# Gating embedding gathers by VectorE's products, with an even plan and a re-ordered opening, in a DLRM tower

### What is the reference?

```python
e = jnp.stack([tbl_0[ids[:, 0]], ..., tbl_39[ids[:, 39]]], axis=1)   # 2048 x 40 x 32
iidx, jidx = jnp.triu_indices(40, k=1)                               # 780 pairs
z = jnp.einsum('bpd,pde,bpe->bp', e[:, iidx], bilinear_matrices, e[:, jidx])
h = jnp.concatenate([z, dense_ctx], axis=1)                          # 780 + 16
h = jnp.maximum(h @ W_top1 + b_top1, 0.0)                            # 512
h = jnp.maximum(h @ W_top2 + b_top2, 0.0)                            # 256
y = h @ W_top3
```

### What was edited?

Six things are changed. A gather's gate after the opening counts DVE's products (`s_prod`) in place of PE's pairs of banks (`s_y`), with the same number. The plan spaces gathers so that every later wave lands 2.5 steps before its turn (3.0 before), at most 0.43 steps apart, and is not set back to step 0 at block 1. Block 0's waves from the fifth on are gated one wave earlier. On PE, the second hot wave of the opening waits once for the last part of its table and then goes by place and not by part. On ACT, the cast of the third wave's first part goes before the saves of the hot waves. On DVE, one-hot matrices and table remainders are interleaved anew, every second wait among the first one-hots is left out, and the ids for later blocks and the fifth remainder are made before the first products.

```diff
--- before.py
+++ after.py
@@ -196,7 +196,7 @@
 
 LANDED, PER_STEP = 10, 2.4
 
-GATHER_EVERY, LANDS_IN = 0.43, 3.0
+GATHER_EVERY, LANDS_IN = 0.43, 2.5
 FREE_WAVES = 3
 
 IDS_AT = [1, 1, 2, 2]
@@ -357,22 +357,21 @@
     waves = [(n, j) for n in range(NB) for j in range(len(cold(n)))]
     turned = {("turn", n, j): 0.0 for n, j in waves}
     turned.update({what: float(s) for s, step in enumerate(ITEMS) for what in step if what[0] == "turn"})
+    last = [sum(BT * len(cold(a)[b]) for a, b in waves[:k + 1]) for k in range(len(waves))]
     at, t = [], 0.0
     for k, (n, j) in enumerate(waves):
-        if (n, j) == (1, 0):
-            t = 0.0
         count = BT * len(cold(n)[j])
         for i in range(count):
             if n == 0 and j < FREE_WAVES:
                 t = -2.0
             elif n == 0:
-                a, b = [turned["turn", 0, j - d] if j - d >= FREE_WAVES - 1 else -1.0 for d in (2, 1)]
+                a, b = [turned["turn", 0, j - d] if j - d >= FREE_WAVES - 1 else -1.0 for d in (3, 2)]
                 t = a + (b - a) * i / count if a >= 0 else -1.0
             else:
-                free = turned[("turn", *waves[k - RING])]
-                t = max(t + GATHER_EVERY, free + 0.5)
+                every = min((turned["turn", *waves[m]] - LANDS_IN - t) / (last[m] - len(at)) for m in range(k, len(waves)))
+                t = max(t + min(every, GATHER_EVERY), turned["turn", *waves[k - RING]] + 0.5)
             at.append(t)
-        assert n == 0 and at[-1] < turned["turn", n, j] or at[-1] + LANDS_IN <= turned["turn", n, j], (n, j, at[-1], turned["turn", n, j])
+        assert n == 0 and t < turned["turn", n, j] or t + LANDS_IN <= turned["turn", n, j] + 0.01, (n, j, t, turned["turn", n, j])
     return at
 
 
@@ -609,7 +608,7 @@
                         m = n * BT + t
                         start = starts[first + BT * i + t]
                         if start >= 0:
-                            pool.wait_ge(s_y, int(2 * start) + 1)
+                            pool.wait_ge(s_prod, int(2 * start) + 1)
                         elif start == -1.0:
                             pool.wait_ge(s_used, sum(PLACES[h[2]] for h in HEAD if h[0] == "hot"))
                         pool.indirect_dma_start(
@@ -667,19 +666,29 @@
 
             def look_up_first(i):
                 at = PASS["hot", 0, i]
-                for part in range(3):
-                    pe.wait_ge(s_cast, casts.index((i, part)) + 1)
+
+                def place(t, part):
+                    v = hot_slot(0, i, t)
+                    if part == 0:
+                        pe.wait_ge(s_hot, v + 1)
+                    for q, f in enumerate(HOT[i]):
+                        c = TAB_AT[f] + t * D
+                        last = pe.matmul(stage(at)[D * q:D * (q + 1), :], parts[:, part, c:c + D], one[:, v, q, :],
+                                         start=t == 0 and part == 0, stop=t == PLACES[i] - 1 and part == 2,
+                                         skip_group_check=True)
+                    if part == 2:
+                        last.then_inc(s_used, 1)
+
+                if i == 0:
+                    for part in range(3):
+                        pe.wait_ge(s_cast, casts.index((i, part)) + 1)
+                        for t in range(PLACES[i]):
+                            place(t, part)
+                else:
+                    pe.wait_ge(s_cast, casts.index((i, 2)) + 1)
                     for t in range(PLACES[i]):
-                        v = hot_slot(0, i, t)
-                        if part == 0:
-                            pe.wait_ge(s_hot, v + 1)
-                        for q, f in enumerate(HOT[i]):
-                            c = TAB_AT[f] + t * D
-                            last = pe.matmul(stage(at)[D * q:D * (q + 1), :], parts[:, part, c:c + D], one[:, v, q, :],
-                                             start=t == 0 and part == 0, stop=t == PLACES[i] - 1 and part == 2,
-                                             skip_group_check=True)
-                        if part == 2:
-                            last.then_inc(s_used, 1)
+                        for part in range(3):
+                            place(t, part)
 
             def look_up(n, i, half):
                 at = PASS["hot", n, i]
@@ -895,12 +904,12 @@
             for i, part in casts[4:6]:
                 cast(i, part)
             save_cols(*HEAD[1])
+            cast(*casts[6])
             for what in HEAD[2:]:
                 save_cols(*what)
             for k in MIXED:
                 if k // PAIR == 0:
                     mix(0, k)
-            cast(*casts[6])
             for n in range(NB):
                 for w in range(NS):
                     pn, pw = (n, w - 1) if w > 0 else (n - 1, NS - 1)
@@ -946,7 +955,7 @@
                 n, i, t = hot_place(v)
                 if v >= HOT_RING:
                     dve.wait_ge(s_used, v - HOT_RING + 1)
-                elif v > 0:
+                elif v > 0 and v % 2 == 0:
                     dve.wait_ge(s_hot, v)
                 if n == 0 and t == 0:
                     dve.wait_ge(s_spread, i + 1)
@@ -994,27 +1003,27 @@
             dve.wait_ge(s_idx, DMA)
             ids_fp16()
             dve.wait_ge(s_count, len(count))
-            for v in range(10):
+            for v in range(5):
                 one_hot(v)
             rest(*rests[0])
-            one_hot(10)
+            one_hot(5)
             rest(*rests[1])
-            one_hot(11)
+            one_hot(6)
+            one_hot(7)
             rest(*rests[2])
-            one_hot(12)
-            one_hot(13)
+            one_hot(8)
+            one_hot(9)
             rest(*rests[3])
-            one_hot(14)
-            one_hot(15)
+            for v in range(10, FIRST_SLOTS):
+                one_hot(v)
+            dve.wait_ge(s_rest_idx, DMA)
+            ids_fp32()
+            rest(*rests[4])
             for n in range(NB):
                 for w in range(NS):
                     for h in range(2):
                         products(n, w, h)
                     if (n, w) == (0, 0):
-                        dve.wait_ge(s_rest_idx, DMA)
-                        ids_fp32()
-                        rest(*rests[4])
-                    if (n, w) == (0, 1):
                         rest(*rests[5])
                     for v in [v for v, s in enumerate(HOT_AT) if s == n * NS + w]:
                         one_hot(v)
```

### Where does the old version spend its time?

One profiled execution on the slowest core, in us unless ns is written; L12 is line 12 of the kernel. 1 busy time (PEld: TensorE's weight loads), 2 busy tenths in 40 slices (PEclk: granted clock), 3 DMA queues, 4 the chain that ended last, 5 costly groups with the idle time before them and its releaser, 6 DMA issues.

```text
span 679.5 us, 24807 instructions
## 1 busy us (share of the span) xinstructions
PE 649.4 (96%) x11178; PEld 390.5 (57%) x11178; DVE 552.5 (81%) x661; ACT 179.8 (26%) x438; POOL 471.9 (69%) x502
## 2 busy tenths in 40 slices
PE   6598999999999999999999999999999899999998
PEld 5455555556655565556655566556655456555556
DVE  6687999789999999878997889877997586778870
ACT  5522214112151114311332113411151112421012
POOL 7677777777777777777777777777777777776000
PEclk9889999999999999999999999999999799999999
DMA  5232425100020000200020000200010000000000
GB/s 143 57 86 53 118 79 163 23 15 15 16 63 16 15 16 15 62 17 15 15 63 15 16 16 16 62 15 15 16 18 15 15 16 15 16 16 16 2 2 0
DMA packets 28290, 23.19 MB, mean 34 GB/s; under 512 B 11753, under 2 KB 24473, under 8 KB 28185
## 3 DMA queue, kind: packets, MB, share of 16 engines
q0 software_dynamic: 15616, 8.03, 7.0%
q1 hardware_dynamic: 11954, 13.08, 6.4%
q10 hardware_dynamic: 616, 0.51, 0.3%
HBM read 21.53 MB, written 0.05 MB: 32 GB/s over the span
## 4 chain that ended last, share of the span: by engine, by line
PE 83%; DVE 7%; POOL 3%; issue 3%; ACT 2%; DMA 2%; ACTq 1%; POOLq 0%; DVEq 0%
PE Y L723 28%; PE ZH L742 26%; PE ZH L768 16%; PE ZH L697 6%; POOL rows L615 3%; DVE one L957 3%; PE ZH L660 3%; DVE prod L988 3%; DMA rows<-tbl,idx 2%; PE Y L777 1%; ACT xcols L846 1%; PE Y L678 1%; DVE tab L943 1%; PE Y L786 1%; ACTq L518 1%
## 5 line engine op out<-in xcount | busy, mean ns | idle before, releaser
L615 POOL DMA_INDIRECT rows<-tbl,idx x488 | 470.4, 964 | 154.1 <-issue 128.1
L988 DVE TENSOR_TENSOR prod<-Y,xcols 128x1024 f32<-128x1024 f32 x336 | 395.1, 1218 | 83.9 <-PE Y L723 81.9
L723 PE MATMUL Y<-xcols,mats 32*128 32x256 f32 (+1 forms) x3712 | 235.5, 399 | 3.5 <-ACT xcols L846 3.4
L742 PE MATMUL ZH<-prod,sel 128*32 128x256 f32 x3200 | 220.2, 387 | 1.2 <-ACT h L876 0.9
L723 PEld LDWEIGHTS Y<-xcols,mats 32*128 32x128 f32 (+1 forms) x3712 | 151.7, 170 | 88.1 <-issue 77.5
L846 ACT ACTIVATE xcols<-ZH 32x256 f32<-32x256 f32 (+3 forms) x219 | 82.5, 377 | 249.4 <-PE ZH L660 175.1
L742 PEld LDWEIGHTS ZH<-prod,sel 128*32 128x32 f32 x3200 | 88.4, 109 | 81.1 <-issue 34.8
L768 PE MATMUL ZH<-z,w_sb 128*32 128x256 f32 x1568 | 106.0, 382 | 0.0
L869 ACT ACTIVATE z<-ZH 128x256 f32<-128x256 f32 x56 | 21.5, 384 | 218.6 <-PE ZH L768 193.9
L957 DVE TENSOR_SCALAR one<-idb,count 125x1024 bf16<-125x1024 f16 (+1 forms) x182 | 76.3, 466 | 3.2 <-ACT idb L856 2.8
L768 PEld LDWEIGHTS ZH<-z,w_sb 128*32 128x32 f32 x1568 | 51.2, 111 | 34.3 <-issue 0.9
(11 more groups left out here) (48 smaller groups left out, 139.8 us busy)
## 6 DMA issues: line engine op xcount, KB each, us to landing
rows<-tbl,idx POOLq DMA_INDIRECT x488, 2.3
idb<-ids_turned SPq DMA_DIRECT2D x21, 256.0 KB
mats<-m_wide SPq DMA_DIRECT2D x16, 192.0 KB, 2.5
w_sb<-w SPq DMA_DIRECT2D x7, 256.0 KB
tab<-tbl SPq DMA_DIRECT2D x6, 112.0 KB
w_sb<-w SPq DMA_DIRECT2D x1, 512.0 KB
tab<-tbl ACTq DMA_DIRECT2D x4, 112.0 KB
mats<-m_wide SPq DMA_DIRECT2D x5, 64.0 KB
```

The lines of the kernel that those rows point to most:

```text
L615: pool.indirect_dma_start(out=rows[:, slot, t, D * q:D * (q + 1)], out_offset=None, in_=tables[f], in_offset=bass.IndirectOffsetOnAxis(ap= ...
L723: last = pe.matmul(Y[p0:p1, bank, cols], mats[D * r:D * (r + 1), u * P + p0:u * P + p1], xcols[D * r:D * (r + 1), n % 2, UNITS[u][1], :], ...
L742: last = pe.matmul(Z[D * q:D * (q + 1), :], sel[:, GF * (SPAN - 1 - o):GF * (SPAN - 1 - o) + 32], prod[:, (2 * s + bank_of(k, q) // 2) % P ...
L988: dve.tensor_tensor(prod[:, half, :, :].rearrange("p b (u c) -> p b u c", c=BLK), Y[:, pair:pair + 2, :].rearrange("p b (u c) -> p b u c", ...
```

### How long did it take before?

| | before |
|---|---|
| time, median of 3 runs (lowest to highest) | 680.16 us (679.23 to 681.39) |
| the profiled execution: time, span | 681.3 us, 679.5 us |
| PE busy | 649.4 us (96%), 11178 matmuls |
| DVE busy | 552.5 us (81%) |
| POOL busy | 471.9 us (69%), 488 gathers of 964 ns on average |
| ACT busy | 179.8 us (26%) |
| mean granted TensorE clock | 0.987 |
| chain that ended last, by engine | PE 83%, DVE 7%, POOL 3%, issue 3%, DMA 2%, ACT 2% |

### What happened to the run time?

Change in run time: -0.51%.

| | before | after |
|---|---|---|
| time, median (lowest to highest) | 680.24 us (678.74 to 681.86, 10 runs) | 676.94 us (675.58 to 677.41, 10 runs) |
| ratio of the times | | 0.9949, 95% interval 0.9937 to 0.9962 |
| the profiled execution: time, span | 681.3 us, 679.5 us | 676.83 us, 675.0 us |

The account below looks back on a forecast made before the run. PE runs end to end except for 4.4 us of waits for rows from saturated GpSimd, plus slow clock. 2.0 us earlier start plus 1.5 us gates and stalls gave 680.2 - 3.5 = 676.7 us, 8 in 10 between 671.5 and 681.0.

Parts of the forecast that it names:

- Gates and count do almost nothing once the kernel runs: After the opening: GpSimd is saturated, idle only 0.3 us of issue before gathers, so a better plan alone gives almost nothing.
- Only the shift of the gathers is kept, not that of PE: At the two late stalls GpSimd's rows set PE's time, so GpSimd's about 2 us is kept, not PE's about 3.
- The two terms of the sum, 2.0 and 1.5 us: Whole kernel: 2.0 us from GpSimd's earlier start, perhaps 1.5 from block 0's gates and shrinking stalls; 3.5 us in all.
- The look-ups' end: Opening: remainders four one-hots earlier bring casts about 2 us sooner, taking 1.6 us off the end of the look-ups.
- GpSimd gains 2 us by the early start: Opening: GpSimd stands 3.76 us until the look-ups' second half is done; ending them earlier gains it about 2 us.
- The ids made in DVE's idle time save 1 to 2 us: Opening: ids and fifth remainder go into DVE's 6.11 us idle, saving 1 to 2 of PE's 2.38 us wait.
- the products' lead, forecast at about 3 us: By the first steps: PE gains about 3 us from the re-ordered opening.
- The slow clock costs some 2 us: Behind the second late stall: granted clock 0.50 for about 4 us, costing some 2 us more.
- The other side, gates that bind by one product later: Tight turns: product count comes later, plan binds, gathers land over a microsecond later, stalls grow: 684 us; slower 0.13.

### Why was the prediction right, and which terms were mis-sized?

The forecast was 676.7 us, 3.5 us less than before: 2.0 us for an earlier start of the gathers and 1.5 us for block 0's gates and smaller stalls. Measured were 676.94 us, 3.3 us less.

The main cause of the 3.3 us: GpSimd's gathers, one every 1.25 us without a pause, set when PE gets its rows at two to four turns between 440 and 605 us, and the change moves that whole row of gathers forward by about 4 us in the profiled execution. At the first of these turns the wave's last gather starts 3.94 us earlier and the turn comes 3.93 us earlier. With four gathers left out of the changed kernel the time fell by another 6.0 us, to 670.98 us: the rows bound the kernel before and bind it still.

**Gates and count do almost nothing once the kernel runs: right.** It was read from GpSimd's idle time, which was 0.3 us before every gather from 440 to 640 us, whoever was named as the releaser. With the count of PE's banks put back alone the changed kernel took 677.32 us against 676.94, intervals overlapping, and again no gather behind the first waited over 0.31 us.

**Only the shift of the gathers is kept, not that of PE: right, though not shown by the changed kernel alone.** It was argued from PE's two waits for rows before, 1.50 and 2.92 us; both are still there after, 1.43 and 2.74. But PE came to the first of them 3.86 us earlier and the gathers 3.94, so there the two can't be told apart. With the count of PE's banks put back they can: PE came to the second wait 4.06 us earlier than before, the last gather of that wave 5.26 us earlier, and PE went on 5.23 us earlier.

**The two terms of the sum, 2.0 and 1.5 us: about right.** With the opening re-ordered alone the kernel took 677.93 us, 2.3 below before; with the gates and the plan alone 679.05, 1.2 below. The second is mainly one gate: the 56th gather waited 1.41 us for PE, and after the change 0.30. The two long stalls shrank by only 0.07 and 0.18 us.

**The look-ups' end: mechanism right, size low.** The forecast had the casts of the table remainders 2 us sooner and the look-ups' end 1.6 us sooner. The four casts behind remainders came 2.4 to 2.8 us sooner and the end 3.00 us (23.38 to 20.38). Behind the last wait for a cast 96 matmuls stood and not 128, and these ran in 2.80 us, 29 ns each, against 5.34 us, 42 ns each: from 18.0 to 20.4 us the granted clock was 1.00 after and 0.70 before. That part was not in the sum.

**GpSimd gains 2 us by the early start: the right size by two errors.** It was to follow from the end of the look-ups, for which GpSimd stood 3.76 us. That wait went away altogether, but the gather behind it came only 1.08 us earlier, because the 12 gathers before it took 15.6 us in all and not 13.2, beside the interleaved remainders and one-hots. Another 0.8 us came by the 22nd gather (1.87 us in all), where fewer were stretched than before. That the two add up to the forecast's 2 us is luck.

**The ids made in DVE's idle time save 1 to 2 us: right for the wait, but it bought no lead.** PE's wait for the turned ids fell from 2.38 to 0.68 us. Yet the products' lead, forecast at about 3 us, was 2.74 us at the first product and 2.54 at the 51st. What it missed is that rows stand behind the ids: a wait of 1.25 us for rows appeared at 31.79 us, since the gather it hung on, the 18th, started only 0.6 us earlier. With the bank count put back the ids were turned 1.68 us sooner still, and that turn came only 0.26 us sooner, after a wait of 3.08 us. Behind it the slow clock may have cost more, though one execution of each can't prove it: the granted clock was 0.50 from 28 to 35 us, against 0.83 before, and 0.76 with the bank count put back, where the lead at the 51st product was 3.98 us.

**The slow clock costs some 2 us: low for the kernel before.** With four gathers less, the products behind the long stall are 5.88 us further ahead of before than in front of it (from 4.03 to 9.91), of which the stall was 2.92; so the clock cost 3.0 us. The forecast had looked at 4 us of slow clock; the granted clock was 0.50 from 528 to 534 us. After the change stall and clock are still there, 1.18 us shorter together, 0.18 by the stall and 1.0 by the clock. A new wait of 0.58 us at 604 us gave part of it back. That this is also why the profiled executions differ by more than the medians is likely, not shown.

**The other side, gates that bind by one product later, did not occur:** no gather in the changed kernel but the first, which waits for the ids to load, has more than 0.31 us of idle time ahead of it.

### What carries over to other kernels?

Before changing the gates of an engine, look whether they hold anything. Here the idle time had one constant length, 0.30 us, whoever was named beside it, and swapping the semaphore that was named changed no time that could be measured: it was the engine's own pace. Then fewer operations, or an earlier first one, move what waits for it; here each gather of 1.25 us that was left out took 1.5 us off the kernel's time. The Trainium skill, "Perfetto Trace Analysis", section "DMA Optimizations", says that balancing DMAs over the engines that can issue them may help where the making of descriptors is the limit. GpSimd's pace is the limit here, 0.95 us of work and 0.30 us of idle time for each gather, but no run shows how much of that is the making of descriptors, and none tried such a move.

### What did the runs show of the hardware?

Gathers got longer beside DVE work from SBUF to SBUF. In the kernel before, from 24 us on, all 362 gathers that ran beside products alone, which read one operand from PSUM, took 0.94 to 0.96 us; of 96 beside one-hots 34 took longer, up to 1.30 us. In the changed kernel's opening, where remainders ran too, they took up to 1.94 us. The Trainium skill, "SBUF — State Buffer", section "Who interferes with whom", says that DVE instructions in two-port modes contend with GpSimd, the one that comes second being blocked, and that those with two SBUF inputs contend with GpSimd where it reads SBUF. The trace agrees in kind, the remainders having two SBUF inputs. But ten one-hots in a row from 6.82 us before left the gathers beside them at 0.94 to 0.95 us, so when a one-hot lengthens a gather, and by how much, stays open.

The granted clock fell around PE's waits of 2.74 to 2.94 us for rows in four kernels, to 0.50, the level of 1.2 GHz, from 528 to 534 us in the kernel before. With the bank count put back it stayed at 2.4 GHz behind a wait of 1.76 us at the same turn, and also behind one of 2.44 us at 603 us (1.00 from 600 to 612 us). That execution took 675.76 us, and the kernel's median is 677.32. The clock goes with a part of the spread from run to run: in the changed kernel the three timed runs with a mean granted clock of 0.995 took 675.58 to 676.00 us, and the others 676.23 to 677.41.

PE's wait at the first turn within block 1 was 1.24 us before, 1.43 with the bank count put back, 1.00 with four gathers less, 0.24 with the gates alone, and absent in the two others. It follows the landing of rows and not the start of the gathers. Before, the last gather of that wave, the 80th, started at 111.11 us and the turn came 6.00 us later; at the two late turns it came 2.37 and 2.44 us later. From 108 to 117 us the DMA engines moved 176 GB/s, from 444 to 450 us 16 GB/s; that this traffic delays the rows is likely, and no run took it away. How much of it is scatter shows in two executions, the changed kernel and then the one with four gathers less, which are the same program up to block 4:

```profile
107.86 0.94 POOL L614 DMA_INDIRECT rows<-tbl,idx  x1 [0.30 <-DVE prod L997]
113.26 0.44 PE L659 MATMUL ZH<-ident,rows 128*128 128x128 f32 x2
```

```profile
107.86 0.94 POOL L614 DMA_INDIRECT rows<-tbl,idx  x1 [0.30 <-DVE prod L997]
114.35 0.41 PE L659 MATMUL ZH<-ident,rows 128*128 128x128 f32 x2 [1.00 <-DMA rows<-tbl,idx]
```

The gather starts at the same time, and PE's lead behind the turn is 3.83 us in one and 2.77 in the other.
